# Another order in DRAM for the rows of each chunk of adj^T

## What was changed

In each chunk the host stores the row of partition p = 4g + t at place (n/4)t + g, where n is the number of partitions: 32t + g in chunks of 128 partitions, 4t + g in the chunk of 16. The load reads the rows back in the order of partitions, so `raw` holds the same words as before. Sizes, number and order of the loads stay.

```diff
+GROUP_ROWS = 4
...
-                src = adj_t[chunk.dram:chunk.dram + chunk.parts * chunk.pitch].rearrange("(p w) -> p w", p=chunk.parts)
-                sp.dma_start(raw[0:chunk.parts, chunk.at:chunk.at + chunk.words], src[:, 0:chunk.words]
+                src = adj_t[chunk.dram:chunk.dram + chunk.parts * chunk.pitch].rearrange("(t g w) -> g t w", t=GROUP_ROWS,
+                                                                                         w=chunk.pitch)
+                sp.dma_start(raw[0:chunk.parts, chunk.at:chunk.at + chunk.words], src[:, :, 0:chunk.words]
                              ).then_inc(raw_loaded[c % LOADS], 16)
...
     for c in CHUNKS:
-        rows = flat[c.dram:c.dram + c.parts * c.pitch].reshape(c.parts, c.pitch)
-        rows[:, 0:c.words] = laps[c.lap, 0:c.parts, c.at:c.at + c.words]
+        rows = flat[c.dram:c.dram + c.parts * c.pitch].reshape(GROUP_ROWS, c.parts // GROUP_ROWS, c.pitch)
+        part = laps[c.lap, 0:c.parts, c.at:c.at + c.words].reshape(c.parts // GROUP_ROWS, GROUP_ROWS, c.words)
+        rows[:, :, 0:c.words] = part.transpose(1, 0, 2)
     return flat
```

## The program it belongs to

```python
def ref(user_feat, item_feat, adj, W_item, b_item, W_user, b_user):
    h = item_feat @ W_item.T + b_item          # 10000 x 128
    b = user_feat @ W_user.T + b_user
    return relu(adj @ h + b)                   # adj is 10000 x 10000, fp32

out = layernorm(x + ref(x, item_feat, adj, W_item, b_item, W_user, b_user))
```

## The kernel as it stood

| | before |
|---|---|
| time, median of 3 runs | 185.78 us (185.27 to 186.25) |
| the profiled execution's own time | 186.36 us |
| its span on the slowest core | 184.6 us (cores 182.0 to 184.6) |
| TensorE busy | 169.7 us, 92% |
| VectorE busy | 141.0 us, 76% |
| ScalarE busy | 110.9 us, 60% |
| moved by DMA | 56.74 MB, mean 307 GB/s |
| the chain that ended last | PE 50%, DMA 34%, DVE 9%, ACT 3% |

### One profiled run, no edit

How to read it: one execution, slowest core, us unless ns; L and a number is a source line. 1 busy time by engine, 2 the same in 40 slices (tenths; PEclk the granted TensorE clock), 3 DMA queues, 4 the chain that set the end, 5 groups by cost and what they waited for, 6 DMA issues and landing times.

```text
span 184.6 us, 2383 instructions; the slowest of 8 cores (182.0 to 184.6 us)
## 1 busy us (share of the span) xinstructions
PE 169.7 (92%) x900; PEld 142.9 (77%) x900; DVE 141.0 (76%) x145; ACT 110.9 (60%) x135; POOL 1.1 (1%) x8
## 2 busy tenths in 40 slices
PE   5089999999999999999989999997999999999981
PEld 1078888888788888888868888775888887787981
DVE  0047859798758879797868897695989968898961
ACT  3036356579574866476285856465855866597821
POOL 2000000000000000000000000000000000000000
PEclk9999999999999999999999999999999999999999
DMA  5899999999999999999999999999999999999111
GB/s 137 223 316 345 341 328 339 338 344 340 336 350 334 343 336 356 318 304 335 360 336 343 343 336 351 341 346 337 339 347 345 333 340 342 307 314 331 60 53 31
DMA packets 10866, 56.74 MB, mean 307 GB/s; under 512 B 1142, under 2 KB 2648, under 8 KB 5736
## 3 DMA queue, kind: packets, MB, share of 16 engines
q1 hardware_dynamic: 10568, 56.33, 90.9%
q10 hardware_dynamic: 288, 0.27, 0.9%
HBM read 55.96 MB, written 0.64 MB: 307 GB/s over the span
## 4 chain that ended last, share of the span: by engine, by line
PE 50%; DMA 34%; DVE 9%; ACT 3%; issue 1%; ACTq 0%
PE acc L420 42%; DMA raw<-adj_t 30%; DVE adj_lo L552 6%; PE ps_h L399 5%; DMA items<-item_t 4%; DVE h_sum L536 2%; ACT adj_hi L488 2%; PE ps_y L441 1%; PE acc L432 1%; ACT h_hi L477 1%; ACT squares L494 0%; DVE y L560 0%; DVE o L573 0%; ACTq L504 0%; ACT std L499 0%
## 5 line engine op out<-in xcount | busy, mean ns | idle before, releaser
L552 DVE TENSOR_TENSOR adj_lo<-raw,adj_hi 128x1250 fp32r<-128x1250 f32 (+4 forms) x87 | 113.2, 1335 | 13.3 <-ACT adj_hi L488 13.1
L488 ACT CAST adj_hi<-raw 128x1250 fp32r<-128x1250 f32 (+4 forms) x87 | 95.8, 1140 | 45.0 <-DMA raw<-adj_t 44.8
L420 PE MATMUL acc<-adj_hi,h_lo 128*128 128x496 f32 (+3 forms) x237 | 62.5, 367 | 3.0 <-ACT adj_hi L488 2.9
L420 PE MATMUL acc<-adj_lo,h_hi 128*128 128x496 f32 (+3 forms) x237 | 61.1, 361 | 0.2
L420 PE MATMUL acc<-adj_hi,h_hi 128*128 128x496 f32 (+3 forms) x237 | 60.3, 358 | 0.0
L420 PEld LDWEIGHTS acc<-adj_hi,h_lo 128*128 128x128 f32 (+1 forms) x237 | 40.2, 193 | 10.1 <-issue 4.4
L420 PEld LDWEIGHTS acc<-adj_lo,h_hi 128*128 128x128 f32 (+1 forms) x237 | 40.0, 192 | 9.0 <-DVE adj_lo L552 3.5
L420 PEld LDWEIGHTS acc<-adj_hi,h_hi 128*128 128x128 f32 (+1 forms) x237 | 40.6, 192 | 6.1
L536 DVE TENSOR_TENSOR h_sum<-ps_h,item_side 128x512 f32<-128x512 f32 (+2 forms) x21 | 13.8, 657 | 20.8 <-PE ps_h L399 20.8
L399 PE MATMUL ps_h<-item_side,items 128*128 128x128 f32 (+1 forms) x158 | 23.1, 297 | 5.9 <-DMA items<-item_t 5.9
L399 PEld LDWEIGHTS ps_h<-item_side,items 128*128 128x128 f32 (+1 forms) x158 | 21.1, 208 | 8.2 <-issue 7.6
(11 more groups left out here) (16 smaller groups left out, 8.5 us busy)
## 6 DMA issues: line engine op xcount, KB each, us to landing
raw<-adj_t SPq DMA_DIRECT2D x39, 1024.0 KB, 25.0
items<-item_t SPq DMA_DIRECT2D x8, 512.0 KB, 24.7
raw<-adj_t SPq DMA_DIRECT2D x2, 784.0 KB, 28.2
raw<-adj_t SPq DMA_DIRECT2D x3, 512.0 KB, 24.1
raw<-adj_t SPq DMA_DIRECT2D x2, 640.0 KB, 8.2
raw<-adj_t SPq DMA_DIRECT2D x1, 1183.0 KB, 28.6
raw<-adj_t SPq DMA_DIRECT2D x1, 927.0 KB, 24.2
raw<-adj_t SPq DMA_DIRECT2D x1, 912.0 KB, 23.6
```

Of the source, the lines that this page charges most:

```text
L420: last = nc.tensor.matmul(acc[s][:, 0:rows], weights[0:unit.parts, h_slot, unit.b0 + b, :], moving[0:unit.parts, at:at + rows], start=not ...
L488: nc.scalar.copy(split_of(adj_hi, u), raw_of(UNITS[u])).then_inc(hi_ready, 1)
L552: nc.vector.tensor_tensor(split_of(adj_lo, u), raw_of(UNITS[u]), split_of(adj_hi, u).bitcast(FP32), ALU.subtract).then_inc(lo_ready, 1)
```

## On the chip

Slower: a run takes 0.77% more time than it did.

The changed kernel took 187.13 us (median of 7 runs, 186.64 to 187.94); the kernel before, run beside it, took 185.87 us (185.27 to 186.49). The ratio is 1.0077, with a 95% interval of 1.0054 to 1.0101: 0.8% slower, where 184.3 us was forecast. The profiled execution took 187.61 us, with spans of 181.8 to 185.8 us on the eight cores (182.0 to 184.6 before); the mean over the cores of the two profiled executions went from 182.6 to 183.9 us.

The account below looks back on a forecast made before the run. The prediction took loads to set the pace by about 7% over TensorE, with queued loads on the chain of waits until 126.4 us. Its sum was 185.8 - 1.5, so 184.3 us, range 180.5 to 188.0 us.

Parts of the forecast that it names:

- Loads set the pace: From 40 to 60 us, a group of four blocks needs 8.3 us of loads against 7.75 us of TensorE, about 7%.
- Only the rate at which memory answers can change: Loads: bytes, instructions and dependencies stay, only addresses move; every per cent of rate moves 126 us of loads by about 1.26 us.
- Engines that start closer together meet less in the memory, 1.2% of rate, -1.5 us: Loads on all cores: streams started 64 KB apart may meet in memory, closer starts less; 1.2% of rate, -1.5 us.
- the prediction's reckoning: Loads: one engine's eight rows come from 256 KB apart, not 64 KB in one piece; neighbouring engines start 16 KB apart, not 64 KB.
- The 16-row chunk may go to fewer engines, but this hides: Small chunk's load, only four groups: landed 6.8 us after issue, ScalarE first took a block at 12.05 us, so it hides.
- The other side: jumps cost 1.5% of rate, 187.7 us: Loads: 256 KB jumps cost locality, 1.5% less rate over 126 us, +1.9 us, 187.7 us; chance of slower 0.28.

## Looking back

### Why the prediction was wrong

The main cause: with the change the sixteen DMA engines that share a load finish further apart, at the same total rate, and a load is usable only when its last share is there. In the changed kernel the last share landed 3.1 us behind the median of the sixteen, in the kernel before 1.7 us; the last landing of a load came 1.25 us later on average, the median share 0.15 us sooner, and the kernel took 1.26 us longer (187.13 us against 185.87 us). Over seven kernels of about the same load rate (one profiled execution each, three of the changed kernel) the time followed this lag: with 1.7 to 2.3 us no difference was measured (ratios 0.9995 to 1.0020), with 2.7 us 1.0028 and 1.0035, with 2.9 to 3.2 us 1.0077 to 1.0097, with 3.85 us 1.0127. So the first 0.4 to 0.6 us of extra lag cost nothing that could be measured, and the near match of 1.25 and 1.26 us is in part chance. Two parts of the change make it. The order of the 128-row chunks, with the 16-row chunk left as it was, cost 0.28% and 0.35% on two chips, 0.5 to 0.7 us. The 16-row chunk, which went from sixteen engines to four, made up the rest: on one chip 0.97% with it and 0.28% without, some 1.3 us, which the intervals leave uncertain by about 0.8 us. The parts don't add: with the 16-row chunk on two engines the ratio was 1.0002 (0.9974 to 1.0030) in the old order of the 128-row chunks and 1.0127 (1.0096 to 1.0158) in the new one, where the new order by itself gave 1.0028 and 1.0035.

Point by point:

- "Loads set the pace": right. The chain of waits of the changed kernel goes through loads up to 159.9 us, even further than before (126.4 us), on the slowest core of each.
- "Only the rate at which memory answers can change": this step failed. The rate was the one thing that stayed: on the mean core 46.09 MB had arrived after 140 us, before 46.12 MB, and from 20 to 140 us every core got 338 to 340 GB/s in both kernels. Nor does the rate go with the time in the other kernels of this speed: the old order with a gap behind every four rows lost no time at 338.1 GB/s on the mean core, and the kernel that lost 1.27% had 338.8 GB/s. What changed is when the slowest of a load's sixteen shares arrives. A sum that prices a load by bytes over GB/s doesn't hold that term.
- "Engines that start closer together meet less in the memory, 1.2% of rate, -1.5 us": this failed too, for the new order gave no rate at all. Another order, with the row of partition 8g + t at place 16t + g and the 16-row chunk as before, lowered it: the mean core got 244 instead of 339 GB/s from 20 to 140 us, the median packet of 8 KB took 539 ns instead of 309 ns, and the kernel 257 us. By the prediction's reckoning engines start closer still there, 8 KB apart, so closer starts did not help in either order; but the jumps between one engine's rows change too, and no run separates the two. The reckoning also rests on each engine taking eight neighbouring partitions, which no trace here shows.
- "The 16-row chunk may go to fewer engines, but this hides": the first half is right, for it reported four landings instead of sixteen. Its own landing did hide: ScalarE took its first block at 11.2 us on the slowest core after, 12.0 us before. What was missed is the burden that those four engines carry ahead of all later loads: 15,000 bytes more on each, 0.7 us by an estimate from 339 GB/s over sixteen engines. With the big chunks reordered the lag stayed larger to the last loads (3.5 us with four engines, 3.0 us with sixteen), and on two engines larger still (4.2 us there, 3.85 us on average, 1.27% slower); with the big chunks in the old order the difference had melted away by the last loads.
- "The other side: jumps cost 1.5% of rate, 187.7 us": near the measured 187.13 us, but by chance and not by its reason, as the rate did not fall.
- Not named ahead, and no cause: the load with a three-dimensional source takes SyncE 535 ns to issue instead of 328 ns (medians). The old order with a gap behind every four rows had the same 535 ns and took 186.12 us, ratio 0.9995 (0.9967 to 1.0023).

What stays open: why the shares of a load drift further apart in the new order of rows than in the old one, and why the old order makes up for a burden on few engines while the new one keeps it. The trace doesn't say which engine moved a packet, so it doesn't say which rows an engine read either, and no run here tells.

### What to carry to other kernels

A load that is spread over the DMA engines costs what its slowest share costs: beside GB/s, look at the spread of a load's landings, and at any small transfer that sits on a few engines ahead of a long stream. Before the outermost dimension of a load's source is cut, check how many landings it will have; the count of the smallest packets on the page of the profile gives it away (12 fewer here for four engines, 14 fewer for two). An order of rows in DRAM that looks neutral, with the same bytes and packets, has to be timed: with the 16-row chunk left as it was, rows stored by fours cost 0.3% here, and rows stored by eights 38%.

### What the runs showed of the hardware

- With all eight cores loading, chunks of 128 rows of 8 KB in which the rows of neighbouring partitions lie 128 KB apart, in groups of eight, got 244 GB/s on the mean core from 20 to 140 us, at a full DMA share and with the same count of packets. With these rows 8 KB apart (the old order) or 256 KB apart in groups of four (the new one) each core got 338 to 340 GB/s.
- A burden of 35,000 bytes more on each of two of the sixteen engines at the start was gone from the spread of a load's landings after some 40 loads of mostly 1 MB in one order of rows (last share 2.46 us behind the median, 2.20 to 2.52 us without the burden), and still there in the other (4.17 us against 2.99 us); each is one profiled execution.
- A third dimension in the source of a load cost SyncE 207 ns per issue (medians 535 and 328 ns), and nothing that could be measured in this kernel, whose queue of loads is some 25 us long.
